# A transformer stack's feed-forward second product, in sixteen pieces over five ticks instead of four groups over four

**Profiler page.** How to read it: one execution, slowest core, us unless ns; L and a number is a source line. 1 busy time by engine, 2 the same in 40 slices (tenths; PEclk the granted TensorE clock), 3 DMA queues, 4 the chain that set the end, 5 groups by cost and what they waited for, 6 DMA issues and landing times.

```text
span 1096.6 us, 22446 instructions
## 1 busy us (share of the span) xinstructions
PE 998.0 (91%) x7904; PEld 673.0 (61%) x7904; DVE 679.5 (62%) x1731; ACT 682.4 (62%) x1581; POOL 375.8 (34%) x610
## 2 busy tenths in 40 slices
PE   8878899899999999989889898999999999899898
PEld 6545557466646576556556566556566657657677
DVE  6678662737744748835773566755756764773761
ACT  4657564764674756755556556684675775765761
POOL 7401140201510841750220060471562352665411
PEclk9899999998999999989899999999999999999999
DMA  6889425024361644854733327659468477954620
GB/s 179 185 196 241 64 77 127 29 73 82 64 150 47 138 139 136 198 187 138 154 94 93 67 97 172 170 174 225 141 168 214 138 210 195 244 193 135 213 77 20
DMA packets 118386, 154.81 MB, mean 141 GB/s; under 512 B 12988, under 2 KB 80956, under 8 KB 118276
## 3 DMA queue, kind: packets, MB, share of 16 engines
q1 hardware_dynamic: 114196, 147.57, 51.2%
q0 software_dynamic: 1936, 3.97, 1.6%
q10 hardware_dynamic: 2144, 1.84, 0.5%
HBM read 134.47 MB, written 18.88 MB: 140 GB/s over the span
## 4 chain that ended last, share of the span: by engine, by line
PE 66%; DVE 13%; ACT 9%; issue 9%; DMA 2%; POOL 0%; DVEq 0%; ACTq 0%; POOLq 0%
PE bank L1567 14%; PE bank L1554 11%; PE bank L1667 10%; PE bank L1681 7%; PE bank L1646 6%; PE bank L1512 5%; DVE mrow L1351 3%; DVE bias L1360 2%; PE bank L1540 2%; PE bank L1525 2%; DMA bias<-in_fside_Bx16xSxS 2%; ACT prob L992 2%; ACT pT L1003 1%; PE bank L1451 1%; ACT L992 1%
## 5 line engine op out<-in xcount | busy, mean ns | idle before, releaser
L995 ACT ACTIVATE bias<-bias,mrow 128x512 f32<-128x512 f32 x256 | 184.0, 719 | 187.2 <-DVE mrow L1360 185.6
L1360 DVE CUSTOM_DVE_ANT_0 bias<-bank,bias 128x512 f32<-128x512 f32 x256 | 175.1, 687 | 200.3 <-PE bank L1646 150.0
L992 ACT ACTIVATE prob<-bank,mrow 128x128 f32<-128x128 f32 (+3 forms) x256 | 134.8, 527 | 182.7 <-DVE mrow L1351 180.8
L1351 DVE TENSOR_REDUCE mrow<-bank 128x1 f32<-128x128 f32 (+3 forms) x256 | 124.2, 487 | 168.6 <-PE bank L1652 167.5
L958 POOL TENSOR_TENSOR bias<-bias,negmask 128x256 f32<-128x256 f32 x256 | 168.4, 690 | 122.0 <-DMA bias<-in_fside_Bx16xSxS 119.5
L1646 PE MATMUL bank<-ks,qs 128*128 128x512 bf16 (+3 forms) x512 | 177.8, 347 | 32.6 <-ACT prob L992 27.9
L925 POOL TENSOR_TENSOR norm_rows_t<-norm_rows_t,minus_half 128x4 f32<-128x4 f32 x23 | 23.7, 1032 | 485.9 <-DVE norm_rows_t L1222 485.8
L1667 PEld LDWEIGHTS bank<-ident,bias 128*128 128x128 f32 x1024 | 123.2, 141 | 91.7 <-ACT bias L995 33.5
L1667 PE MATMUL bank<-ident,bias 128*128 128x128 f32 x1024 | 155.5, 275 | 25.2 <-ACT pT L1003 23.6
L1554 PE MATMUL bank<-hT,w 128*128 128x512 f32 x352 | 167.1, 602 | 2.4 <-ACT gT L1048 1.5
L1567 PE MATMUL bank<-w,gT 128*128 128x256 f32 x704 | 160.4, 381 | 0.0
(11 more groups left out here) (181 smaller groups left out, 1223.1 us busy)
## 6 DMA issues: line engine op xcount, KB each, us to landing
bias<-in_fside_Bx16xSxS SPq DMA_DIRECT2D x128, 512.0 KB, 4.2
w<-in_L_cond_W SPq DMA_DIRECT2D x16, 1024.0 KB, 5.6
qs<-q_parts SPq DMA_DIRECT2D x30, 384.0 KB, 9.5
ks<-k_parts SPq DMA_DIRECT2D x30, 384.0 KB, 11.2
q_parts<-parts SPq DMA_DIRECT2D x80, 128.0 KB
k_parts<-parts SPq DMA_DIRECT2D x48, 128.0 KB
w<-in_L_cond_Wi SPq DMA_DIRECT2D x4, 1024.0 KB, 5.5
w<-in_L_cond_Wo SPq DMA_DIRECT2D x4, 1024.0 KB, 5.5
```

Source lines behind the costliest of these rows:

```text
L992: act.activation(prob_of(U), score_bank[U % 2][:, 0:n], ACT.Exp, bias=mrow[:, U % ROW_RING:U % ROW_RING + 1], accum_out=rsum[:, U % ROW_RI ...
L995: act.activation(prob_of(U), prob_of(U), ACT.Exp, scale=-1.0, bias=mrow[:, U % ROW_RING:U % ROW_RING + 1], accum_out=rsum[:, U % ROW_RING: ...
L1351: v.tensor_reduce(m, score_bank[U % 2][:, 0:n], AX_X, ALU.max, negate=True).then_inc(max_done, 1)
L1360: v.tensor_tensor_reduce(out=prob_of(U), in0=score_bank[U % 2][:], in1=prob_of(U), scale=-1.0, scalar=3e38, op0=ALU.add, op1=ALU.min, accu ...
```

**Timings so far.**

| | before |
|---|---|
| median of 3 runs | 1097.66 us (1097.04 to 1098.56) |
| span of the profiled execution | 1096.6 us |
| TensorE (PE) busy | 998.0 us (91%) |
| VectorE (DVE) busy | 679.5 us (62%) |
| ScalarE (ACT) busy | 682.4 us (62%) |
| GpSimd (POOL) busy | 375.8 us (34%) |
| L1567, products of `ff_out` | 160.4 us |
| share of PE in the chain that ended last | 66% (DVE 13%, ACT 9%, issue 9%) |

**Computes.**

```python
def L0(x, g):                                    # 16 heads of 16
    h = layernorm(x, gamma1, beta1)
    Q, K, V = h @ Wq + bq, h @ Wk + bk, h @ Wv + bv
    attn = softmax(where(causal, Q @ K.T / sqrt(16), -inf))
    x1 = x + (attn @ V) @ Wo + bo
    h2 = layernorm(x1, gamma2, beta2)
    x2 = x1 + gelu(h2 @ W1 + b1) @ W2 + b2       # W1: 256x1024, W2: 1024x256
    return x + g * (x2 - x)
def L1(x):                                       # adapter, 64 wide
    hid = gelu(x @ down_W.T + down_b) @ expert_W[idx].T + expert_b[idx] + domain_emb[idx]
    return layernorm(hid @ up_W.T + up_b + x)
def L2(x):
    return layernorm(gelu(x @ Wi[e] + bi[e]) @ Wo[e] + bo[e] + x)
def L3(x):
    x = ln(x) * (1 + scale) + shift
    probs = softmax(where(mask, -inf, q @ k.T / 4 + attention_bias))
    x = x + (probs @ v) @ Wo + bo
    h = ln(x) * g2 + beta2
    return x + gelu2(h @ W1 + b1) @ W2 + b2
```

**Patch.**

`plan_ffn` places `ff_out` in sixteen pieces (a quarter of the 8 products of each 128 tokens) over five ticks, 9 to 13 from the block's start: four pieces in the first and three in each of the others. Before, they were four steps in ticks 9 to 12. The two `ff_add` go from ticks 11 and 13 to 12 and 14, the adapter and the last store follow one tick later, and the load of the next block's second weights is placed behind the last piece. The next stages of other blocks and norms stay where they were. The first six single products of `hidden` lie three and three in ticks 0 and 1 (before: four and two); the other ten and the activations keep their ticks. Queries, keys, values and output projection are placed in finer steps, in the same ticks, with one exception: in the very first attention the addition of the first half of the values goes from 12 to 7 ticks from the block's start. The weights by which the plan shares out the mask addition between TensorE and GpSimd are given for each piece.

```diff
-def plan_ffn(t, s, f):
-    for j, (dt, da) in enumerate(zip((0, 0, 1, 3, 4, 5, 7, 8), (1, 1, 1, 5, 5, 5, 8, 8))):
-        at(t + dt, "pe", "hidden", s, f, j)
-        at(t + da, "a", "gelu", s, f, j)
-    for i in range(NT):
-        at(t + 9 + i, "pe", "ff_out", s, f, i)
-    at(t + 11, "v", "ff_add", s, f, 0)
-    at(t + 13, "v", "ff_add", s, f, 1)
+NG = 4
+FFN_SHAPE = (2, 3, 3, 7, 2, 9, 5)
+def spread(start, length, n):
+    return [start + k * length // n for k in range(n)]
+def plan_ffn(t, s, f, shape=FFN_SHAPE):
+    a, start2, b, start3, c, start_out, d = shape
+    first, second, third = spread(0, a, 6), spread(start2, b, 6), spread(start3, c, 4)
+    for n, dt in enumerate(first + second + third):
+        at(t + dt, "pe", "hidden", s, f, n // ND, n % ND)
+    for j, dt in enumerate([a - 1] * 3 + [start2 + b - 1] * 3 + [start3 + c - 1] * 2):
+        at(t + dt, "a", "gelu", s, f, j)
+    outs = spread(start_out, d, NT * NG)
+    for n, dt in enumerate(outs):
+        at(t + dt, "pe", "ff_out", s, f, n // NG, n % NG)
+    at(t + outs[2 * NG - 1] + 1, "v", "ff_add", s, f, 0)
+    at(t + outs[-1] + 1, "v", "ff_add", s, f, 1)
+    return t + start_out + d + 1
...
-def block0(t, s):
+def block0(t, s, *shape):
     plan_turn(t, s, 1)
-    plan_ffn(t + 3, s, 0)
-    t += 17
+    adapter(plan_ffn(t + 3, s, 0, *shape), s)
+def adapter(t, s):
     at(t, "pe", "turn_expert", s)
     plan_turn(t, s, 2)
...
-qkv0(-14, 0, 13, ((6, 12), (12, 13)))
+qkv0(-14, 0, (0, 1, 6, 12, 13, 14))
...
-PE_LOAD = {"turn_tokens": 9, "qk": 17, "v": 17, "project": 17, "hidden": 17, "ff_out": 34, "turn_expert": 2, "down": 9, "expert": 5,
+PE_LOAD = {"turn_tokens": 9, "qk": 8.5, "v": 8.5, "project": 8.5, "hidden": 8.5, "ff_out": 8.5, "turn_expert": 2, "down": 9, "expert": 5,
            "up": 9}
...
-            def ff_out(s, f, t):
+            def ff_out(s, f, t, g=0):
                 if (s, f) == (LAST_SEQ, 2):
                     return last_out(s, t)
                 n = FFN[s, f]
-                if t == 0:
+                if t == 0 and g == 0:
                     pe.wait_ge(w2_in, 16 * (n + 1))
-                for j in range(NF):
-                    if t == 0 and j in (0, 6, 7):
-                        pe.wait_ge(g_done, NF * n + max(6, j + 1))
+                    pe.wait_ge(g_done, NF * n + 6)
+                for j in range(g * NF // NG, (g + 1) * NF // NG):
+                    if t == 0 and j >= 6:
+                        pe.wait_ge(g_done, NF * n + j + 1)
                     mm = pe.matmul(dense_bank[FF_OUT_BANK[t // 2]][:, (t % 2) * D:(t % 2 + 1) * D],
                                    gT[:, j, t * P:(t + 1) * P], w2[:, j, :], start=j == 0, stop=j == NF - 1)
-                if t % 2:
+                if t % 2 and g == NG - 1:
                     mm.then_inc(f2_psum, 1)
...
             def turn_expert(s):
                 pe.wait_ge(expert_in, 16 * EXPERT_LOADS * (s + 1))
-                pe.wait_ge(ff_done, 2 * FFN[s, 0] + 2)
+                dense_banks_free(issued)
```

More of the change, by code:

```diff
@@ L128, in plan_turn @@
     at(t + 1, "a", "feature_half", s, k)
[L131 to L144, removed]
@@ L147, in plan_ffn, with plan_qkv @@
-def plan_ffn(t, s, f):
-    for j, (dt, da) in enumerate(zip((0, 0, 1, 3, 4, 5, 7, 8), (1, 1, 1, 5, 5, 5, 8, 8))):
-        at(t + dt, "pe", "hidden", s, f, j)
-        at(t + da, "a", "gelu", s, f, j)
-    for i in range(NT):
-        at(t + 9 + i, "pe", "ff_out", s, f, i)
-    at(t + 11, "v", "ff_add", s, f, 0)
-    at(t + 13, "v", "ff_add", s, f, 1)
+def plan_qkv(t, s, l, shape=(0, 1, 2, 4, 6, 7)):
+    q0, k0, v0, v1, q1, k1 = shape
+    for c, (q, k) in enumerate(((q0, k0), (q1, k1))):
+        for i, product in ((2 * c, q), (2 * c + 1, k)):
+            for x in range(ND):
+                at(t + product, "pe", "qk", s, l, i, x)
+            at(t + k, "a", "hi", s, l, i)
+            at(t + k + 1, "v", "rest", s, l, i)
+            at(t + k + 2, "a", "mid", s, l, i)
+            at(t + k + 3, "v", "lo", s, l, i)
+            at(t + k + 3, "sp", "parts", s, l, i)
+    for i, dt in enumerate((v0, v1)):
+        for x in range(2):
+            at(t + dt, "pe", "v", s, l, 2 * i + x)
+        at(t + dt + 1, "v", "v", s, l, i)
@@ L159, in plan_half @@
 def plan_half(t, s, i):
-    at(t, "pe", "project", s, 1, i)
+    for x in range(2):
+        at(t, "pe", "project", s, 1, 2 * i + x)
     at(t + 1, "v", "residual", s, 1, i)
@@ L188, in plan_half, with out, qkv0 @@
             at(t + 6 + x, "sp", "store_part", s, 1 + x)
-def plan_out(t, s, l):
+def out(t, a, second=1, ahead=6):
+    s, l = ATTENTIONS[a]
+    at(t - ahead, "p", "res_out", s, l)
     for i in range(2):
-        at(t + i, "pe", "project", s, l, i)
-        at(t + i + 1, "v", "residual", s, l, i)
-def qkv0(t, s, *places):
+        for x in range(2):
+            at(t + second * i, "pe", "project", s, l, 2 * i + x)
+        at(t + second * i + 1, "v", "residual", s, l, i)
+def qkv0(t, s, *shape):
     plan_turn(t, s, 0)
-    plan_qkv(t + 3, s, 0, *places)
-def block0(t, s):
+    plan_qkv(t + 3, s, 0, *shape)
+def block0(t, s, *shape):
     plan_turn(t, s, 1)
-    plan_ffn(t + 3, s, 0)
-    t += 17
+    adapter(plan_ffn(t + 3, s, 0, *shape), s)
+def adapter(t, s):
     at(t, "pe", "turn_expert", s)
@@ L217, in block0, with block2, qkv3, block3 @@
     at(t + 7, "v", "up_add", s, 1)
-def block2(t, s):
+def block2(t, s, *shape):
     plan_turn(t, s, 3)
     at(t + 1, "p", "res_l2", s)
-    plan_ffn(t + 3, s, 1)
-def qkv3(t, s):
+    plan_ffn(t + 3, s, 1, *shape)
+def qkv3(t, s, *shape):
     plan_turn(t, s, 4)
-    plan_qkv(t + 3, s, 1)
-def block3(t, s):
+    plan_qkv(t + 3, s, 1, *shape)
+def block3(t, s, *shape):
     plan_turn(t, s, 5)
-    plan_ffn(t + 3, s, 2)
-    at(t + 17, "a", "store", s)
+    at(plan_ffn(t + 3, s, 2, *shape), "a", "store", s)
 def norm(k):
@@ L248 @@
     [(2, norm(0), 1), (8, qkv0, 1), (24, norm(0), 2)],
[L249 to L255, removed]
+    [(8, out, 0), (11, qkv0, 2), (12, norm(1), 0), (23, block0, 0), (48, norm(3), 0), (55, block2, 0)],
+    [(8, out, 1), (8, norm(4), 0), (15, norm(5), 0), (22, norm(1), 1), (23, qkv3, 0), (35, block0, 1), (42, norm(0), 3), (60, norm(3), 1)],
+    [(3, block2, 1), (20, out, 2), (20, norm(4), 1), (23, qkv0, 3), (27, norm(1), 2), (34, norm(5), 1), (36, block0, 2), (61, norm(3), 2)],
+    [(8, out, 3), (11, qkv3, 1), (12, norm(6), 0), (23, block2, 2), (40, block3, 0), (41, norm(4), 2), (48, norm(5), 2)],
+    [(8, out, 4), (11, qkv3, 2), (12, norm(1), 3), (23, block0, 3), (48, norm(3), 3), (55, block2, 3)],
+    [(8, out, 5), (9, norm(4), 3), (16, norm(5), 3), (23, norm(6), 1), (24, qkv3, 3), (36, block3, 1)],
+    [(8, out, 6), (9, norm(6), 2), (15, block3, 2)],
 ]
-OUTPUT_AT = [None, 8, 8, 20, 8, 8, 8, 8]
 for _a, (_s, _l) in enumerate(ATTENTIONS):
@@ L276 @@
 for _a, _stages in enumerate(BESIDE):
[L277 to L281, removed]
+    for _t, _plan, *_args in _stages:
+        _plan(UNITS * _a + _t, *_args)
 at(UNITS * LAST_ATT + 30, "p", "res_out", LAST_SEQ, 1)
@@ L348 @@
 OUTP = order("pe", "project", lambda a: a[:2])
-QKV_BEFORE = {sf: sum(1 for t, e, st, a in EVENTS if e == "pe" and st == "qk" and a[2] == 0 and t < t0)
-              for t0, sf in sorted((t, a[:2]) for t, e, st, a in EVENTS if e == "pe" and st == "hidden" and a[2] == 0)}
+QKV_BEFORE = {sf: sum(1 for t, e, st, a in EVENTS if e == "pe" and st == "qk" and a[2:] == (0, 0) and t < t0)
+              for t0, sf in sorted((t, a[:2]) for t, e, st, a in EVENTS if e == "pe" and st == "hidden" and a[2:] == (0, 0))}
 QKV_BEFORE[LAST_SEQ, 2] = len(ATTENTIONS)
@@ L1496, in hT_ready, with qk @@
                 pe.wait_ge(hT_v, TURN[s, k] + 1)
-            def qk(s, l, i):
-                if i == 0:
+            def qk(s, l, i, c):
+                if i == 0 and c == 0:
                     hT_ready(s, 0 if l == 0 else 4)
[L1501 to L1506, removed]
+                    if l == 0:
+                        pe.wait_ge(load_a, 16 * LOADS_A)
+                        pe.wait_ge(setup_v, SETUP_SCALE)
+                    else:
+                        pe.wait_ge(setup_p, SETUP_P)
+                if i == 2 and c == 0:
@@ L1507, in qk @@
                     pe.wait_ge(v_done, 4 * ATT[s, l] + 2)
-                if i == 3:
+                if i == 3 and c == 0:
                     pe.wait_ge(rest_done, 4 * ATT[s, l] + 1)
                 w, c0 = (wk[l] if i % 2 else wq[l]), (i // 2) * P
[L1511 to L1514, removed]
+                mm = pe.matmul(dense_bank[QK_BANK[i]][:], w[:, c, c0:c0 + P], hT[:, c, :], start=c == 0, stop=c == ND - 1)
@@ L1515, in qk, with v_rows @@
+                if c == ND - 1:
+                    mm.then_inc(qk_psum, 1)
+                if i == 3 and c == ND - 1:
                     issued["qkv"] += 1
-            def v_rows(s, l, i):
-                if ATT[s, l] == 0:
+            def v_rows(s, l, t):
+                i = t // 2
+                if ATT[s, l] == 0 and t % 2 == 0:
```

(43 more changed lines are left out.)

**Outcome.** About level: a run takes 0.29% more time than it did.

The changed kernel takes 1101.1 us (median of 20 runs, 1097.23 to 1103.89), the kernel before 1096.9 us beside it (20 runs, 1092.76 to 1103.25). The ratio is 1.0029, with a 95% interval of 1.0015 to 1.0043: slower by about 3.2 us (the two medians lie 4.2 us apart). The forecast was faster, 1095.2 us.

A forecast was written before the change was run, and what follows sets the result against it. TensorE was taken to set the pace where the change acts; 1097.66 us less 3.3 for saved waits plus 1.2 for late additions gave 1095.6, lowered to 1095.2 us for mask additions, range 1090.0 to 1099.5 us.

The forecast's parts named there:

- a last 0.4 us taken off for mask additions: Near the blocks: if the mask addition leaves TensorE there, somewhat less time, 1095.2 us in place of 1095.6 us.
- The term for the gain: Behind the eleven blocks: one light tick and about one 0.60 us wait for ScalarE fewer each; half of 6.6 us, 3.3 us.
- The step that failed: Behind each block: one light tick fewer means about one TensorE wait for ScalarE less, 0.60 us.
- The term for the lateness: Second residual addition one tick later: in four places an output projection or transpose waits for its bank, 0.3 us each, 1.2 us.
- The term that had been set to nothing: First hidden products, placed three and three in ticks 0 and 1: counted as nothing.
- The rival: Adapter and norms, latency chains, end one tick later; TensorE waits another 0.8 us at eight places: 1101 us; slower had chance 0.22.

**Why the prediction was wrong.**

The prediction said: five ticks leave one light tick fewer behind each block, with it about one of TensorE's waits for ScalarE is saved, and half of eleven such waits is 3.3 us; late additions, for which TensorE must wait in four places, cost 1.2 us; the finer placing of the first product is worth nothing; in sum 1095.2 us, faster, with a last 0.4 us taken off for mask additions that might leave TensorE, which no run tests. The measured time is 1101.1 us against 1096.9 us of the kernel before.

**The main cause.** The change is slower because what follows a feed-forward block, the two additions and the adapter, lies one tick later while all other stages stay. With the pieces over five ticks and these steps in their old ticks the kernel took 0.9975 of before; with them one tick late, which is the changed kernel, 1.0029, and 1.0007 in a second measurement: 0.3 to 0.5%, 3.5 to 6 us. With the pieces over four ticks, and with nothing else changed, the same lateness cost 9.4 us (1105.67 against 1096.27 us, uncertain by about 3 us); 4.4 to 5.3 us of that stand in the stretches in which the clock did not drop. Part of the difference in the ratios, 0.25% of the 0.3 to 0.5, was still there with the additions early and only the adapter and the last store late, but the intervals are too wide to divide it surely. Against the loss stands a gain from the finer placing of the first product. With that placing put back, the changed kernel took 1.0044 of before (1.0021 to 1.0067), and in the stretches without a drop of the clock it is 4.1 to 5.3 us longer than before.

**The term for the gain was wrong.** Spreading by itself gave 0.0 us (1096.28 against 1096.27 us, uncertain by about 3 us), and 0.7 to 1.3 us in the stretches in which the clock did not drop, where 3.3 us had been counted. The step that failed is that one light tick fewer behind a block is one wait for ScalarE less: it takes the fifth tick for one in which TensorE has idle time. Behind a block TensorE doesn't wait at once: the other engines had starved, and it runs ahead for a few ticks first. In the block at 489 us before the change the last second product ended at 501.5 us, and TensorE worked on until 507.1 us before it waited. In all eleven blocks three ticks became shorter by about 2.6 us together and the fifth longer by 2.1 to 3.1 us, even with everything behind the block in its old ticks. In a block whose fifth tick holds the products with the values (1.08 us) it went from 1.77 to 4.85 us, and the block came out 0.5 us longer.

**The term for the lateness was too small, and it counted the wrong wait.** 0.3 us in four places had been counted, where a product or a transpose needs the bank at once. That wait did not grow: before the change TensorE waited for the additions of these blocks 1.4 us in four waits, and neither profile of the changed kernel shows one. What grew is its wait for the last step of a norm, from one (L1251 before) to three (L1270 after):

```profile
PE bank L1451 <- DVE xy L1251: 0.6, 1, 0.6
...
PE bank L1470 <- DVE xy L1270: 1.7, 3, 1.1
```

Two other prices were missed. In a light tick VectorE's addition of 0.69 us is no longer hidden beside TensorE's products with the values: the tick behind the products took 1.94 us in place of 1.22 us. Part of that comes back in the tick that the addition has left; late additions alone were worth 0.2 us in that block with five ticks, and all that is late 0.6 us with four. And the adapter meets the other engines' work at another point. Rows of the timeline of ScalarE and TensorE before the change, in the adapter of the fourth sequence:

```profile
766.79 1.07 PE L1590 MATMUL bank<-gT,exp_wt 64*64 64x512 f32 x2
...
767.36 0.70 ACT L995 ACTIVATE bias<-bias,mrow 128x512 f32<-128x512 f32 x1
...
768.07 0.67 ACT L1064 ACTIVATE eT<-bank,exp_b 64x512 f32<-64x512 f32 x1
...
768.79 1.99 PE L1595 MATMUL bank<-up_t,eT 65*128 65x256 f32 x8
```

and after it:

```profile
767.70 1.07 PE L1612 MATMUL bank<-gT,exp_wt 64*64 64x512 f32 x2
...
768.51 0.72 ACT L1014 ACTIVATE bias<-bias,mrow 128x512 f32<-128x512 f32 x1
...
769.23 0.71 ACT L1014 ACTIVATE bias<-bias,mrow 128x512 f32<-128x512 f32 x1
...
769.93 0.67 ACT L1083 ACTIVATE eT<-bank,exp_b 64x512 f32<-64x512 f32 x1
...
770.65 2.00 PE L1617 MATMUL bank<-up_t,eT 65*128 65x256 f32 x8 [0.91 <-ACT eT L1083]
```

Before, the expert's product ended at 767.86 us and its activation began 0.21 us later, behind one exponential that had run meanwhile. Now the product ends at 768.77 us and two exponentials keep ScalarE until 769.93 us, 1.16 us later; TensorE waits 0.91 us, and the additions and the norm follow from there. With the products over four ticks, block and adapter together (units 354 to 373) took 47.75 us with everything behind the products late and 46.36 us with it early. But this meeting is the smaller part. With five ticks and only the adapter late, the same two exponentials came first and TensorE waited the same 0.91 us, and these units took 46.33 us, against 45.96 us with everything early and 47.32 and 46.99 us in two profiles of the changed kernel, whose additions are late too.

**The term that had been set to nothing was not nothing.** The first product of the block in three and three, not four and two, is worth 3.9 us: with four and two put back the changed kernel took 1105.58 us against 1101.70 us, and five blocks were 0.8 to 0.9 us longer each. It works against the outcome and offsets most of what the lateness costs. With it, and with four ticks and everything early, the kernel took 0.9976 of before (0.9949 to 1.0004).

**The rival had the direction and part of the mechanism; its time is luck.** The prediction's strongest way to a slower kernel was that adapter and norms, chains of latency, end one tick later against stages that stay, with 1101 us. A slower kernel had been given a chance of 0.22. Lateness is the cause, but of the additions as well as of the adapter, and seven blocks without an adapter lose by it too. The rival's arithmetic (0.8 us at eight places, less a gain of 3.3 us that isn't there, and without the 3.9 us of the first product) comes to the measured time only because its errors offset each other.

**What stays open.** How large the loss against the kernel before is: 3.2 us in the first measurement (ratio 1.0015 to 1.0043), 0.8 us in the second (0.9984 to 1.0030). In the stretches in which the clock dropped in neither profile, the changed kernel is between 1.3 us shorter and 1.0 us longer than before, by where they are cut; against four ticks with everything early it is 1.7 to 3.6 us longer. The rest of the differences lies in stretches with drops. In both profiles of the changed kernel the granted clock halved for 3.4 us at 364 us, and the units 191 to 198 took 13.55 us in place of 11.46 us without a drop. With five ticks and everything early, and with four ticks and everything late, there were two drops there (16.9 us). Neither before, nor with four ticks, nor with the additions put back, nor in the changed kernel with the old first product was there one, and over all executions the mean clock is 0.989 before and after, so that the change brings drops is not shown. With four ticks it was 0.990 with everything early and 0.986 with everything late, so there it may. The mask additions of one pair of heads that went to GpSimd, the 29 copies that the changed kernel gives to the other engine, and the first value addition weren't tried alone.

**What to carry to other kernels.**

In a software pipeline, a slot with less work in it isn't idle time: look at the slot that is to take the work, engine by engine, and see whether its length is already set by the engine that gets more. Moving a producer by one slot is a change of its own for all that follows it; price it by a run that moves only the followers, before a gain from balance is believed. When stretches of two traces are compared, cut them behind the last slot that the change touches, or work that has only crossed the cut looks like a gain. Here a split that let a switch of ScalarE's table begin earlier was worth more (3.9 us) than the balance that the change was made for.

**What the runs showed of the hardware.**

TensorE's granted clock drops to half, the lower of its two levels (1.2 and 2.4 GHz), several times in an execution, at places that differ between kernels and in part between profiles. The stretches around one of these places, of the changed kernel (us, busy time and number of instructions of PE, PEld, DVE, ACT and POOL, granted clock, DMA share, GB/s):

```profile
361.00:364.20 3.20, 1.74 (x10) 0.87 (x11) 2.89 (x11) 2.60 (x7) 1.86 (x4) 1.00 0.28 83
364.20:367.60 3.40, 3.07 (x38) 2.12 (x38) 2.02 (x4) 2.11 (x6) 3.23 (x7) 0.50 1.12 213
```

and of the changed kernel with the old first product:

```profile
360.90:364.10 3.20, 1.55 (x10) 0.66 (x8) 3.13 (x12) 2.49 (x7) 1.60 (x3) 1.00 0.18 39
364.10:367.50 3.40, 3.40 (x48) 2.14 (x47) 3.05 (x9) 2.74 (x8) 3.22 (x7) 1.00 1.09 229
```

TensorE had been busy about half of the time ahead of both, 54% and 48%, and the clock dropped behind the first alone; the units 191 to 198, which hold that drop, took 2.1 us more than without it. Executions of one kernel differ by about 1%, and the clock goes with it: the changed kernel's four executions with a mean clock of 0.994 took 1097.2 to 1099.1 us, its four with 0.986 took 1101.2 to 1103.9 us. The Trainium skill (TensorE: Matmul & The Clock Gate, What's actually happening) gives the same two levels, 2.4 GHz and half of it. The traces agree: in all eight profiles every drop is to 0.5 of the clock. Differences of 0.3% between kernels therefore need many executions, or a comparison unit by unit in stretches without a drop.
